# Three small steps of each layer normalisation written as one-tensor operations with per-partition scalars

### Which function is being tuned?

```python
def _layernorm(x, axis=-1, eps=1e-05):
    m = jnp.mean(x, axis=axis, keepdims=True)
    v = jnp.var(x, axis=axis, keepdims=True)
    return (x - m) / jnp.sqrt(v + eps)
...
# x: (2, 512, 1024) f32, ctx_4096: (2, 1024, 1024) f32
    x = _layernorm(x + _L0_attn_ref(x, L0_attn_wq, L0_attn_wk, L0_attn_wv, L0_attn_wo), axis=-1)
    x = _layernorm(x + _L0_xattn_ref(x, ctx_4096, L0_xattn_x1_scale, ...), axis=-1)   # fake_quant(x) @ fake_quant(ctx)
    x = _layernorm(x + _L0_ffn_ref(x, L0_ffn_w_gate, L0_ffn_w_up, L0_ffn_w_down), axis=-1)
    return x
```

### What was edited?

Each of three links on one column per partition is issued as `tensor_scalar`, which reads one tensor and takes its other operands as per-partition scalars. Before, they were `scalar_tensor_tensor` or `tensor_tensor`, which read two tensors. The values computed, the tiles, the order and the semaphores stay. The five links of each normalisation remain five instructions, and the general path's own copy of these steps (not taken by these inputs) isn't touched.

```diff
@@ -2134,15 +2134,13 @@
                     if i == 1:
-                        dve.scalar_tensor_tensor(out=sq, in0=r0, scalar=r0, in1=var, op0=ALU.mult,
-                                                 op1=ALU.mult).then_inc(ln_step[k], 1)
+                        dve.tensor_scalar(sq, r0, r0, var, ALU.mult, ALU.mult).then_inc(ln_step[k], 1)
                     if i == 2:
                         dve.tensor_scalar(corr, sq, -0.5, 1.5, ALU.mult, ALU.add).then_inc(ln_step[k], 1)
                     if i == 3:
-                        dve.tensor_tensor(inv, r0, corr, ALU.mult).then_inc(ln_step[k], 1)
+                        dve.tensor_scalar(inv, r0, corr, None, ALU.mult).then_inc(ln_step[k], 1)
                     if i == 4:
-                        dve.scalar_tensor_tensor(out=offset, in0=mean, scalar=-1.0, in1=inv, op0=ALU.mult,
-                                                 op1=ALU.mult).then_inc(ln_scale[k], 1)
+                        dve.tensor_scalar(offset, mean, inv, -1.0, ALU.mult, ALU.mult).then_inc(ln_scale[k], 1)
```

### What does the profiler show before the change?

The page is one execution under the profiler, slowest core; times in us unless marked ns, Lnnn a source line. Parts: engine busy times, 40 slices in busy tenths (PEclk is TensorE's granted clock), DMA queues, the critical chain, the costliest instruction groups (busy, mean ns, idle before and its releaser), DMA issues.

```text
span 1525.9 us, 23142 instructions
## 1 busy us (share of the span) xinstructions
PE 1478.1 (97%) x7516; PEld 1213.2 (80%) x7533; DVE 957.8 (63%) x1680; ACT 721.6 (47%) x1440; POOL 646.7 (42%) x577
## 2 busy tenths in 40 slices
PE   7899999999999999999999999999699999999996
PEld 6788888888878888888888888887478888888643
DVE  7644444445566687787777777878854444444497
ACT  5433333333445465666666565744652222222464
POOL 4577777776556445545555555534620000000000
PEclk9999999999999999999999999999899999999998
DMA  6477777777653767667675757640102122122111
GB/s 220 147 276 276 276 276 275 276 276 258 236 179 114 285 221 246 222 219 249 212 262 188 264 180 268 228 172 1 56 29 97 69 103 103 69 103 88 44 42 70
DMA packets 101909, 273.72 MB, mean 179 GB/s; under 512 B 10464, under 2 KB 10848, under 8 KB 101856
## 3 DMA queue, kind: packets, MB, share of 16 engines
q1 hardware_dynamic: 101856, 273.06, 50.9%
HBM read 181.27 MB, written 91.75 MB: 179 GB/s over the span
## 4 chain that ended last, share of the span: by engine, by line
PE 60%; DVE 4%; ACT 2%; DMA 2%; issue 2%; POOL 1%; SPq 0%; ACTq 0%; DVEq 0%
PE ps L1093 10%; PE ps L1092 10%; PE ps L926 7%; PE ps L927 7%; PE ps L928 7%; PE ps L1100 4%; PE ps L877 2%; PE ps L878 2%; PE ps L879 2%; PE ps L908 2%; PE ps L909 2%; PE ps L890 2%; PE ps L907 2%; PE ps L1011 1%; DMA q_raw<-q_rows 1%
## 5 line engine op out<-in xcount | busy, mean ns | idle before, releaser
L1092 PE MATMUL ps<-xt_h,w_h 128*128 128x512 f32 x704 | 274.5, 390 | 0.0
L1093 PE MATMUL ps<-xt_l,w_h 128*128 128x512 f32 x704 | 273.9, 389 | 0.0
L858 PE MATMUL ps<-xo_h,wb_h 128*128 128x512 f32 x644 | 252.0, 391 | 8.8 <-issue 6.4
L859 PE MATMUL ps<-xo_l,wb_h 128*128 128x512 f32 x644 | 251.6, 391 | 0.0
L860 PE MATMUL ps<-xo_h,wb_l 128*128 128x512 f32 x644 | 251.3, 390 | 0.0
L926 PE MATMUL ps<-wo_h,o_h 128*128 128x512 f32 x512 | 206.3, 403 | 0.2 <-DVE resid L1961 0.2
L927 PE MATMUL ps<-wo_l,o_h 128*128 128x512 f32 x512 | 199.8, 390 | 0.0
L928 PE MATMUL ps<-wo_h,o_l 128*128 128x512 f32 x512 | 199.6, 390 | 0.0
L1719 POOL TENSOR_TENSOR pm_l<-pt_l,upto 128x512 fp32r<-128x512 f32 x64 | 82.4, 1287 | 251.0 <-DVE pt_l L1951 251.0
L1092 PEld LDWEIGHTS ps<-xt_h,w_h 128*128 128x128 f32 x704 | 132.1, 188 | 27.6
L1093 PEld LDWEIGHTS ps<-xt_l,w_h 128*128 128x128 f32 x704 | 132.2, 188 | 27.4
(11 more groups left out here) (179 smaller groups left out, 3123.4 us busy)
## 6 DMA issues: line engine op xcount, KB each, us to landing
raw<-w_att SPq DMA_DIRECT2D x47, 512.0 KB, 5.5
f_raw<-w_gu SPq DMA_DIRECT2D x44, 512.0 KB, 5.0
u_gu<-f_unit SPq DMA_DIRECT2D x44, 512.0 KB, 3.8
w_h<-u_gu SPq DMA_DIRECT2D x44, 512.0 KB, 4.1
wp_raw<-w_att SPq DMA_DIRECT2D x32, 512.0 KB, 5.9
wo_high<-wp_h SPq DMA_DIRECT2D x32, 512.0 KB, 2.8
wo_low<-wp_l SPq DMA_DIRECT2D x32, 512.0 KB, 4.1
q_rows<-c SPq DMA_DIRECT2D x64, 256.0 KB, 2.9
```

The costliest lines, as they stand in the source:

```text
L858: pe.matmul(prod_ps[i], wh, chunk(xo_h[i], c), start=(i in OPENS and c == 0), stop=False, skip_group_check=True)
L859: pe.matmul(prod_ps[i], wh, chunk(xo_l[i], c), start=False, stop=False, skip_group_check=True)
L1092: pe.matmul(dst, w, xt_h[:, c, rows], start=(c == 0), stop=False)
L1093: last = pe.matmul(dst, w, xt_l[:, c, rows], start=False, stop=(c == DC - 1))
```

### What were the times without the change?

| what | before |
|---|---|
| time, median of 3 runs (range) | 1529.78 us (1528.65 to 1530.12) |
| the profiled execution, its time and its span | 1527.69 us, span 1525.9 us |
| TensorE busy, whole span | 1478.1 us (97%) |
| VectorE / ScalarE / GpSimd busy | 957.8 / 721.6 / 646.7 us |
| TensorE busy, 1050 to 1070 us | 19.85 of 20 us, granted clock 1.00 |
| TensorE busy, 1070 to 1095 us | 14.73 of 25 us, granted clock 0.92 |
| TensorE busy, 1095 to 1110 us | 11.26 of 15 us, granted clock 0.79 |
| L2137, 24 operations of 128x1 | 201 / 219 / 1606 ns (shortest, median, longest) |
| L2142, 24 operations of 128x1 | 149 / 158 / 2125 ns |
| L2144, 24 operations of 128x1 | 140 / 158 / 160 ns |
| pieces of L2137 in the chain of waits, 1070 to 1104 us | 0.60, 1.51, 1.51 us |
| pieces of L2142 in the same stretch | 1.28, 1.28, 1.28 us |

### What was expected?

TensorE was taken to bound nearly the whole kernel, except 1070 to 1110 us, where the chain runs through VectorE and ScalarE. Sum: 1529.8 - 6.6 + 1.0 + 0.1 = 1524.3 us, range 1521.5 to 1528.0.

### What happened to the run time?

The kernel needs nearly the same time, 0.41% less.

The changed kernel took 1523.80 us (median of 8, 1520.74 to 1525.22) against 1529.59 us (median of 8, 1528.09 to 1530.74) for the kernel before. The ratio is 0.9959, 95% interval 0.9950 to 0.9968: about 6 us faster. The profiled execution took 1523.61 us, with a span of 1521.9 us.

A forecast was written before the change was run, and what follows sets the result against it.

The forecast's parts named there:

- That the waits go, and not only the links' own time: Links beside GpSimd additions: one-tensor form removes the holds; strongest counter-case, scalar reads held too, ends at 1530.6 us.
- What three slots of the middle stage give, 6.6 us, less 1.0 us because TensorE's own work comes to limit them: 1070 to 1110 us: link pieces of 7.5 us fall to 0.9; TensorE's transposes and cross product take back 1 us.
- That waits before 1070 us give nothing: Before 1070 us: held links lie under a busy TensorE, so removing their waits gains nothing.
- The price of a per-partition scalar, 0.06 us, and 0.1 us at the end: Each per-partition scalar read seems to cost 0.06 us; three links on the chain at the very end add 0.1 us.

### Why was the prediction right?

**The cause.** The kernel is 6 us faster because three one-column VectorE operations of each normalisation (the links) no longer wait for GpSimd. With two tensors read from SBUF they stood still when they met a GpSimd operation that reads SBUF, until that operation ended. In the kernel before, 15 of the 72 uses of these links took 0.32 to 2.12 us, and each of the 15 ended within 0.02 us of the end of such an operation. In the 30 us from 1073 to 1103 us, where VectorE and ScalarE set the pace, this put pieces of 0.60, 1.51, 1.51 and three times 1.28 us into the chain of waits. As `tensor_scalar` with per-partition scalars the same steps run inside such an operation in 0.20 to 0.27 us. Where GpSimd's two large reading operations were replaced by memsets, which only write, the kernel with the old links took 1522.6 us and the one with the new links 1524.2, not told apart. In that kernel with the old links three two-tensor links ran while GpSimd was in memsets, in 0.16 to 0.20 us, and four others waited, up to 0.97 us, for the operations left that read one tensor. So without the reads the old form costs nothing extra that these runs can tell.

The Trainium skill says the same in "SBUF — State Buffer", section "Who interferes with whom": a VectorE instruction with two SBUF inputs contends with a GpSimd instruction that reads SBUF, not with one that only writes it. By that rule, the trace agrees on each side: a `tensor_tensor` held to the end of an addition of 2.35 us, another passing a memset in 0.16 us. The Trainium skill's "DVE: scalar operands, raw-bit mode, write accounting and state across instructions", section "Scalar operands", says that a bf16 or int32 scalar given per partition doesn't take up the second tensor stream. The scalars here are f32; the new links, with one or two of them and a longest time of 274 ns in 72 uses, agree.

**That the waits go, and not only the links' own time: right.** The forecast read this from a single case, a larger one-tensor operation with per-partition scalars that ran beside a GpSimd addition and wasn't held, though its tensor lay in PSUM. It carried over to a tensor and scalars that all lie in SBUF.

**What three slots of the middle stage give, 6.6 us, less 1.0 us because TensorE's own work comes to limit them: right in kind.** A slot is measured from the start of one tile's cross-product addition on VectorE to that of the next. The three slots shrank from 9.27, 10.24 and 10.24 us to 7.75, 9.14 and 7.75, together by 5.1 us against the 5.6 forecast. The outer two gave what their waits had cost (1.5 and 2.5 us). The middle one gave only 1.1, because TensorE's 6.65 us of transposes, turn and cross product became its limit. In it the eight transposes took 1.97 us, at a granted clock of 0.50 (1.2 of 2.4 GHz), after TensorE had stood idle for 3.72 us; in the slot behind it, after 1.17 us idle and at a granted clock of 1.00, they took 1.09 us:

```profile
1083.80:1086.00 2.20, 2.20 (x13) 2.14 (x14) 2.13 (x10) 1.12 (x2) 2.20 (x2) 0.50 0.00 0
...
1091.60:1093.40 1.80, 1.72 (x24) 1.67 (x26) 1.76 (x7) 0.00 (x0) 1.80 (x2) 1.00 0.00 0
```

Each row has the stretch, its length, the busy time of TensorE's matmuls and weight loads, VectorE, ScalarE and GpSimd, the granted clock, and the use of DMA. What went back to TensorE was 1.4 us, a term undersized by 0.4, and all of it in one slot.

**That waits before 1070 us give nothing: right, within 0.4 us.** Links waited up to 2.1 us there, but TensorE was busy for 19.85 of 20 us from 1050 to 1070 us, before and after. From the start of the first normalisation to that of the first slot it took 45.1 us before and 44.7 after.

**The price of a per-partition scalar, 0.06 us, and 0.1 us at the end: near.** With one more such scalar each, the medians rose from 219 to 268, 158 to 206 and 158 to 214 ns. At the very end, where all links are on the chain, the stretch from the reciprocal to the last scaling went from 1.03 to 1.19 us, so 0.16 us.

**The total: 1524.3 forecast, 1523.8 measured, in part by luck.** The spans of the two profiled executions differ by 4.0 us: the first normalisation began 1.1 us later in the changed kernel (1028.8 against 1027.7 us), the way from there to the first slot took 0.4 us less, the three slots 5.1 us less, and all behind them 0.4 us more. So the slots are the only place of a gain of this size. But they gave 0.5 us less than forecast, while the medians moved by 5.8 us, more than the 5.5 forecast; what the rest of the 5.8 us came from, and why the start moved by 1.1 us ahead of the change, stays open. The profiled execution of the kernel before was 1.9 us under its median.

**What the forecast didn't see** is how the links depend on each other. The last link never took above 160 ns before, since link 3, just ahead of it, had waited GpSimd out. With its two-tensor form put back alone into the changed kernel, it reached 1782 ns and the kernel took 1526.5 us, about half of the gain lost. With the first link put back alone, that link waited up to 1.59 us and the kernel took 1525.1 us, which can't be told from the full change: its longest wait lay in the slot that TensorE limits and wasn't in the chain of waits. That slot still took 1.3 us longer in this kernel's profile, since the cross product ran at a lower granted clock (4.96 us against 3.64), and whether the wait had a part in that isn't shown. Which wait counts depends on where GpSimd stands when a link arrives.

### What carries over to other kernels?

When a one-column VectorE operation shows a median of 0.2 us and a maximum of 1 to 2 us, compare its end with the end of the GpSimd operation beside it. If they coincide, write it with one tensor and per-partition scalars, and do so for every operation of the chain, also for those that look harmless: a two-tensor step left behind takes the wait over. Count the gain only in stretches where this chain sets the pace, and only until the next engine's own work fills the slot.

### What did the runs show of the hardware that had not been expected?

- A per-partition scalar costs about 0.06 us on an operation of 128x1, per scalar: 206 ns with one, 268 ns with two, 147 ns with immediates alone (medians of 24 in the changed kernel).
- A GpSimd operation that reads only one tensor holds a two-tensor VectorE operation as well (0.64 us for a link of 0.22), while a memset of as many elements doesn't. The kernel before shows it too: 4 of its 15 waits are for such operations.
- A two-tensor VectorE operation that waits during one GpSimd operation gets in before the next, even where that follows at once: with the first link alone put back, it ended at 1085.49 us, 0.05 us after GpSimd's next addition was shown to start, and that addition took 2.35 us as ever. The same holds for 6 of the 15 waits of the kernel before, so in these runs a link paid at most the rest of the operation it met. Once the link right behind such a one, begun 0.06 us after the next GpSimd operation was shown to start, passed as well, in 0.16 us (1108.57 us in the kernel before); the shortest distance at which one was held was 0.08 us.
